# Attention probabilities: split into two 16-bit pieces and transposed by DMA, with the division by the sums moved behind the products with the values

## The chip, the cores and the metric

The program runs on one core of a Trainium2 chip. The metric is the time of one execution on the device in microseconds (us); for the kernel before it is the median of three runs.

## What is computed

The reference is one transformer block on 16 batches of 256 tokens with 256 features, in which attention and feed-forward both read the normalised tokens and both are added to the input:

```
xn = layernorm(x)
q = xn @ Wq;  kv = xn @ Wkv;  k = kv @ Wk;  v = kv @ Wv          # 16 heads of 16 features
scores = q k^T / 4, masked (causal, window 128, first 16 tokens kept)
attn = softmax(scores);  out = (attn @ v) @ Wo
gate, up = xn @ Wg^T, xn @ Wu^T                                   # 2048 units, 4-bit weights, block scales
x = x + out + (gelu(gate) * up) @ Wd^T
```

## The kernel before

The feed-forward weights are decoded once, while the first batch runs, and then stay on the chip. Every operand of a product with weights is held as two 16-bit pieces, a high one and the rest, and a product is three 16-bit matmuls (high times high, high times low, low times high) that add up in one PSUM bank.

A batch is 16 steps. A step is one head of the attention together with one sixteenth (128 units) of the feed-forward. All five engines run programs written out by hand, in which the work of a step stands in a fixed order; counting semaphores tie them together. The work around the batch (projections of the next batch's queries, keys and values, the output projection of the batch before, loads and stores) hangs on certain steps. In the functions called `batch`, `i` is the step, and `n` counts the steps of all batches.

What each engine does in step i of a steady batch:

- TensorE: `scores` of head i (into the one bank `sc_ps`), `gate_up` (12 matmuls into `gu0` or `gu1` in turn), `down` of step i-2 (6 matmuls into `acc`), `transpose_probs` of step i-2: three 128x128 transposes of 32-bit numbers from `probs` into `pT_ps`. At step 10 (first eight heads) and step 2 of the next batch (last eight) comes `attend`: the transposed probabilities times the values, in 32 bits, four heads side by side in four 32-column quadrants, into `o_ps`.
- VectorE: `maxima` (adds the mask, takes the negated maximum of each row, writes `probs`), `twice_gelu` and `gated` of step i-1, `reciprocals` of the row sums, `intermediate_hi` of step i-1, `polynomial` of step i. Pieces of the other work stand between `twice_gelu` and `gated`.
- ScalarE: `exponentials` (two instructions, with the row sums), `squares` of `gu`, `store_pT` (copies `pT_ps` to SBUF), `tanhs`. Work of other kinds stands before `tanhs`.
- GpSimd: `intermediate_lo` of step i-1, then `scale_probs`, which multiplies the probabilities by the reciprocals. In the first batch ScalarE does the scaling, since GpSimd makes the low weight pieces (`weights_lo`).
- SyncE issues all DMAs of a batch: loads of tokens, stores of the result, and the way of queries and keys through DRAM, which lays them out as stacked pieces.

The order of two neighbouring steps is tied by these waits: `scores` of a step needs `maxima` of the step before; `gate_up` needs `gated` of two steps before; `polynomial` needs `squares`, which stand behind `exponentials` on ScalarE, which need `maxima`; and `maxima` of the next step stand behind `polynomial` on VectorE:

```
dve.wait_ge(sq_done, n + 1)        # polynomial
...
pe.wait_ge(inter_done, n - 1)      # gate_up
...
pe.wait_ge(max_done, 2 * n)        # scores
```

Of the kernel before, what the change touches and what calls it, by code (L numbers as in the profile page):

```python
# [41 lines left out]
KEPT = 12  # L42
EPS = 1e-5
# [17 lines left out]
def some(count):  # L61

    return not isinstance(count, int) or count > 0


def layer(nc, x, wq, wkv, wk, wv, wo, packed, scales, out):
    ctx = ExitStack()
    with ctx:
# [36 lines left out]
        v_pad = sb("v_pad", [P, 2, TT, H, 2 * HD])  # L105
        nmax = sb("nmax", [P, 2, TT])

        probs = sb("probs", [P, 4, 3 * P])
        rowsum = sb("rowsum", [P, 4, TT])
        rrow = sb("rrow", [P, 4, TT])  # L110
        pT = sb("pT", [P, KEPT, 3 * P])
        o_hi = sb("o_hi", [P, 2, S], F16)
        o_lo = sb("o_lo", [P, 2, S], F16)
        sq = sb("sq", [P, 2, S])
        poly = sb("poly", [P, 2, S])
        th = sb("th", [P, 2, S])
        gelu = sb("gelu", [P, 2, S])
# [20 lines left out]
        pT_ps = bank("pT_ps")  # L138
# [12 lines left out]
        passed = sem("passed")  # L151
# [7 lines left out]
        v_done, v_stored = sem("v_done"), sem("v_stored")  # L159
# [3 lines left out]
        recip_done, normed = sem("recip_done"), sem("normed")  # L163
        pT_done, pT_stored, pv_done = sem("pT_done"), sem("pT_stored"), sem("pv_done")
# [6 lines left out]
        def alone(eng):  # L171


            eng.sem_inc(passed, 1)
# [9 lines left out]
        def _(sp):  # L184
# [3 lines left out]
            def store_rows(b, par):  # L188


                sp.wait_ge(q_split, b + 1)
                sp.dma_start(q_dram[par].rearrange("p (twice c) n -> p twice (c n)", twice=2),
                             q_pieces[:, :].rearrange("p (one c) t s -> p one (c t s)", one=1).to_broadcast([P, 2, 4 * S])).then_inc(q_rows_stored, 16)
                sp.wait_ge(k_split, b + 1)
                for first_row in range(2):
                    sp.dma_start(k_dram[par, :, first_row:4:2], k_pieces[:, :].rearrange("p c t s -> p c (t s)")).then_inc(k_rows_stored, 16)
# [4 lines left out]
            def load_stacks(b, par):  # L201

                sp.wait_ge(q_rows_stored, 16 * Q_STORES * (b + 1))
                sp.dma_start(q_stack[:, par, :, :], q_dram[par].rearrange("(g o d) c n -> (o d c) g n", o=2, d=HD)).then_inc(q_loaded, 16)
                sp.wait_ge(k_rows_stored, 16 * K_STORES * (b + 1))
                for o in range(2):
                    sp.dma_start(k_stack[64 * o:64 * o + 64, par, o, :, :], stack_rows(k_dram, par)[o]).then_inc(k_loaded, 16)

            def batch(b, par, first, last):
                if not (first or last):  # L210

                    sp.wait_ge(xn_ready, TT * (b + 1))
                    alone(sp)
                    load_tokens(b + 1)

                if some(b):
                    sp.wait_ge(ffn_done, b)
                alone(sp)
                sp.dma_start(x_res[:, :, :], x_tok[b]).then_inc(res_loaded, 16)
                if not first:  # L220
                    if some(b):
                        sp.wait_ge(out_ready, b)
                    alone(sp)
                    sp.dma_start(out_tok[b - 1], o_sb[:, :].rearrange("p (t d) -> p t d", t=TT)).then_inc(out_stored, 16)
                if not last:
                    store_rows(b + 1, 1 - par)

                    if some(STEPS * b):
                        sp.wait_ge(scores_done, STEPS * b)
                    alone(sp)  # L230
                    load_stacks(b + 1, 1 - par)
# [21 lines left out]
            store_rows(0, 0)  # L253
# [11 lines left out]
            for c in range(3, CHUNKS):  # L265
                load_chunk(c)
# [4 lines left out]
            sp.wait_ge(out_ready, B)  # L271
            sp.dma_start(out_tok[B - 1], o_sb[:, :].rearrange("p (t d) -> p t d", t=TT)).then_inc(out_stored, 16)
# [4 lines left out]
        def _(pool):  # L277
# [11 lines left out]
            def norm_tokens(b, t):  # L289

                pool.wait_ge(rstd_done, b + 1)
                if some(b):
                    pool.wait_ge(x_transposed, b)
                alone(pool)
# [9 lines left out]
            def scale_probs(n, i):  # L304
                pool.wait_ge(recip_done, n + 1)
                alone(pool)
                r = i % 4
                nc.gpsimd.tensor_scalar(probs[:, r, 0:P], probs[:, r, 0:P], rrow[:, r, 0:1], 1.0, ALU.mult, ALU.mult)
                nc.gpsimd.tensor_scalar(probs[:, r, P:3 * P], probs[:, r, P:3 * P], rrow[:, r, 1:2], 1.0,  # L309
                                        ALU.mult, ALU.mult).then_inc(normed, 1)  # L310

            def batch(b, par, first, last):
                for i in range(STEPS):
                    n = STEPS * b + i
                    if not (first and i == 0):
                        intermediate_lo(n - 1, (i - 1) % STEPS)
                    if not first:
                        scale_probs(n, i)

                    if i == 1 and not last:  # L320
                        inverse_deviation(b + 1)
                        norm_tokens(b + 1, 0)
                    if i == 2 and not last:
                        norm_tokens(b + 1, 1)
# [6 lines left out]
            nc.gpsimd.memset(v_pad[:, :, :, :, :], 0.0).then_inc(const_ready, 1)  # L331
# [26 lines left out]
            batch(B - 1, 1, False, True)  # L358
            intermediate_lo(STEPS * B - 1, STEPS - 1)


        @block.scalar
        def _(act):
# [15 lines left out]
            def latent_hi(b):  # L379


                if some(b):
                    act.wait_ge(v_done, b)
# [3 lines left out]
            def queries_hi(b):  # L387
                if some(b):
# [4 lines left out]
            def keys_hi(b):  # L393
                if some(b):
# [527 lines left out]
```

## Time and profile before

| | |
|---|---|
| median of 3 runs | 826.16 us (826.11 to 826.24) |
| the profiled execution | 824.63 us |
| its span, first to last instruction | 822.8 us |
| TensorE busy | 93% of the span |
| VectorE, ScalarE, GpSimd busy | 79%, 74%, 52% |

The span of the profile is 1.8 us shorter than the time of the same execution, and that execution is 1.5 us below the median. Step times below are taken inside the span.

### The profile page before, as it was taken

What the parts mean: (1) busy time and instruction counts of PE and PEld (TensorE: products, weight loads), DVE (VectorE), ACT (ScalarE), POOL (GpSimd) and SP (SyncE); (2) the same over time, 40 slices, a digit from 0 to 9 for tenths busy, and PEclk for the clock granted to TensorE, in tenths of its full rate; (3) what the DMA queues carried; (4) which work ended last, traced back from release to release, by engine and by line L of the source; (5) the groups of instructions that cost most, each with busy time, mean ns of one, the idle gap of its engine ahead of it and who ended that gap; (6) DMA issues with size and microseconds to landing.
All of it is one profiled execution on the core that took longest, in us unless ns stands there. A gap on an engine that the chain in (4) does not pass through costs nothing.

```text
span 822.8 us, 22800 instructions
## 1 busy us (share of the span) xinstructions
PE 765.0 (93%) x7584; PEld 668.7 (81%) x7584; DVE 646.4 (79%) x2547; ACT 606.7 (74%) x1980; POOL 427.9 (52%) x808
## 2 busy tenths in 40 slices
PE   2256799999999999999999999999999999999997
PEld 1145588898888889888888889888888988888885
DVE  4588687888878788877878797887878888787875
ACT  2267887877777787877777787877877787877775
POOL 4334544645556464555555555555546555554553
PEclk9589999999999999999999999999999999999999
DMA  3732301303030131303022130303013030402100
GB/s 121 209 99 64 116 16 39 104 15 117 27 108 23 54 91 40 91 28 116 15 90 53 41 103 15 117 27 108 24 43 101 32 99 27 117 15 78 53 14 14
DMA packets 46841, 54.81 MB, mean 67 GB/s; under 512 B 3076, under 2 KB 40452, under 8 KB 46724
## 3 DMA queue, kind: packets, MB, share of 16 engines
q1 hardware_dynamic: 46724, 53.36, 21.7%
q8 instruction: 60, 0.98, 0.5%
q14 instruction: 57, 0.47, 0.2%
HBM read 32.37 MB, written 20.97 MB: 65 GB/s over the span
## 4 chain that ended last, share of the span: by engine, by line
PE 82%; DVE 6%; issue 3%; ACT 3%; DMA 3%; POOL 2%; SPq 1%; DVEq 0%; ACTq 0%; POOLq 0%
PE gu L716 36%; PE acc L716 18%; PE pT_ps L800 9%; PE m L716 8%; PE o_ps L828 6%; PE sc_ps L716 5%; DMA sc<-scales 2%; POOL w_lo L280 1%; DVE probs L596 1%; PE m L736 1%; DMA k_rows<-k_pieces 1%; DVE inter L621 1%; DVE moved L508 1%; DVE i_hi L629 1%; ACT probs L421 1%
## 5 line engine op out<-in xcount | busy, mean ns | idle before, releaser
L301 POOL TENSOR_TENSOR i_lo<-inter,i_hi 128x256 f16<-128x256 f32 x256 | 172.3, 673 | 367.3 <-DVE i_hi L629 367.3
L716 PE MATMUL gu<-xT_hi,w_hi 128*128 128x256 f16 x1024 | 280.9, 274 | 12.4 <-POOL w_lo L280 7.8
L716 PE MATMUL gu<-xT_lo,w_hi 128*128 128x256 f16 x1024 | 280.6, 274 | 0.0
L716 PE MATMUL gu<-xT_hi,w_lo 128*128 128x256 f16 x1024 | 280.6, 274 | 0.0
L596 DVE CUSTOM_DVE_ANT_0 probs<-sc_ps,mask 128x128 f32<-128x128 f32 (+1 forms) x512 | 162.7, 354 | 93.5 <-PE sc_ps L716 89.8
L419 ACT ACTIVATE probs<-probs,nmax 128x128 f32<-128x128 f32 x256 | 102.7, 401 | 99.6 <-DVE nmax L596 89.2
L446 ACT ACTIVATE pT<-pT_ps 128x384 f32<-128x384 f32 x256 | 125.4, 490 | 32.6 <-PE pT_ps L800 29.9
L716 PE MATMUL acc<-w_hi,i_hi 128*128 128x256 f16 x512 | 139.9, 273 | 5.7 <-POOL i_lo L301 5.7
L716 PE MATMUL acc<-w_lo,i_hi 128*128 128x256 f16 x512 | 139.9, 273 | 0.0
L716 PE MATMUL acc<-w_hi,i_lo 128*128 128x256 f16 x512 | 139.9, 273 | 0.0
L800 PE MATMUL pT_ps<-ident,probs 128*128 128x128 f32 x768 | 126.1, 273 | 1.5 <-ACT pT L446 1.5
L421 ACT ACTIVATE probs<-probs,nmax 128x256 f32<-128x256 f32 x256 | 126.3, 493 | 0.0
L439 ACT ACTIVATE th<-poly 128x256 f32<-128x256 f32 x256 | 106.2, 415 | 25.3 <-DVE poly L607 18.8
L716 PEld LDWEIGHTS gu<-xT_hi,w_hi 128*128 128x128 f16 x1024 | 100.5, 98 | 27.0 <-POOL w_lo L280 9.2
L621 DVE SCALAR_TENSOR_TENSOR inter<-gelu,gu 128x256 f32<-128x256 f32 x256 | 106.5, 416 | 14.9 <-issue 0.6
L309 POOL TENSOR_SCALAR probs<-probs,rrow 128x256 f32<-128x256 f32 x240 | 115.8, 482 | 0.0
L613 DVE SCALAR_TENSOR_TENSOR gelu<-th,gu 128x256 f32<-128x256 f32 x256 | 107.1, 418 | 10.4 <-ACT th L439 10.3
L716 PEld LDWEIGHTS gu<-xT_hi,w_lo 128*128 128x128 f16 x1024 | 100.7, 98 | 12.2
L716 PEld LDWEIGHTS gu<-xT_lo,w_hi 128*128 128x128 f16 x1024 | 100.7, 98 | 11.5
L607 DVE SCALAR_TENSOR_TENSOR poly<-sq,gu 128x256 f32<-128x256 f32 x256 | 105.8, 413 | 0.5
L716 PE MATMUL sc_ps<-k_stack,q_stack 128*128 128x128 f16 (+1 forms) x512 | 85.0, 248 | 20.1 <-DMA k_stack<-k_rows 16.7
L800 PEld LDWEIGHTS pT_ps<-ident,probs 128*128 128x128 f32 x768 | 92.1, 141 | 4.8 <-issue 0.9
(76 smaller groups left out, 1243.4 us busy)
## 6 DMA issues: line engine op xcount, KB each, us to landing
q_rows<-q_pieces SPq DMA_DIRECT2D x16, 512.0 KB, 3.1
k_rows<-k_pieces SPq DMA_DIRECT2D x32, 256.0 KB, 2.9
k_stack<-k_rows SPq DMA_DIRECT2D x32, 256.0 KB, 4.2
q_stack<-q_rows SPq DMA_DIRECT2D x15, 512.0 KB, 4.0
x_in<-x SPq DMA_DIRECT2D x16, 256.0 KB, 4.6
x_res<-x SPq DMA_DIRECT2D x16, 256.0 KB, 2.8
out<-o_sb SPq DMA_DIRECT2D x16, 256.0 KB, 2.1
pk<-packed SPq DMA_DIRECT2D x8, 384.0 KB
```

The lines of the kernel that those rows point to most:

```text
L301: nc.gpsimd.tensor_tensor(i_lo[:, i % 4, :], inter[:, i % 2, :], i_hi[:, i % 4, :], ALU.subtract).then_inc(i_split, 1)
L309: nc.gpsimd.tensor_scalar(probs[:, r, P:3 * P], probs[:, r, P:3 * P], rrow[:, r, 1:2], 1.0, ALU.mult, ALU.mult).then_inc(normed, 1)
L419: nc.scalar.activation(probs[:, r, 0:P], probs[:, r, 0:P], ACT.Exp, bias=nmax[:, m, 0:1], scale=-1.0, accum_out=rowsum[:, r, 0:1])
L421: nc.scalar.activation(probs[:, r, P:3 * P], probs[:, r, P:3 * P], ACT.Exp, bias=nmax[:, m, 1:2], scale=-1.0, accum_out=rowsum[:, r, 1:2]) ...
L439: nc.scalar.activation(th[:, i % 2, :], poly[:, i % 2, :], ACT.Tanh, scale=GELU_SLOPE * MLP_DOWN).then_inc(th_done, 1)
L446: nc.scalar.activation(pT[:, n % KEPT, :], pT_ps[:, 0:3 * P], ACT.Copy).then_inc(pT_stored, 1)
L596: nc.vector.tensor_tensor_reduce(out=probs[:, r, c0:c1], in0=sc_ps[:, c0:c1], in1=mask[:, c0:c1], scale=-1.0 / HD ** 0.5, scalar=3e38, op0 ...
L607: nc.vector.scalar_tensor_tensor(out=poly[:, i % 2, :], in0=sq[:, i % 2, :], scalar=1.0, in1=gu[i % 2][:, 0:S], op0=ALU.add, op1=ALU.mult) ...
L613: nc.vector.scalar_tensor_tensor(out=gelu[:, i % 2, :], in0=th[:, i % 2, :], scalar=1.0, in1=gu[i % 2][:, 0:S], op0=ALU.add, op1=ALU.mult) ...
L621: nc.vector.scalar_tensor_tensor(out=inter[:, i % 2, :], in0=gelu[:, i % 2, :], scalar=0.5 * MLP_DOWN * MLP_DOWN, in1=gu[i % 2][:, S:2 * S ...
L716: op = nc.tensor.matmul(out_, w, m, start=begin and j == 0, stop=end and j == len(terms) - 1, skip_group_check=loose)
L800: op = nc.tensor.transpose(pT_ps[:, P * c:P * c + P], probs[:, i % 4, P * c:P * c + P], ident[:, :])
```

## The change

Each head's probabilities stay undivided after the exponential. ScalarE writes their high 16-bit piece and GpSimd the low one, side by side as one tile of 128 x 768, and SyncE issues one DMA transpose a head, which lays all six 128x128 blocks into `pT`. The values `v_pad` become two 16-bit pieces too, and `attend` becomes three 16-bit products. The row sums of all heads of a batch are kept; once a batch their reciprocals are taken, widened to 512 columns (`widen`, GpSimd), transposed by TensorE into the bank that the probabilities' transposes leave (`spread_sums`, bank `r_ps`), copied to SBUF by ScalarE (`spread_kept_here`), and multiplied into the attention output on VectorE (`normed`). The low piece of that output moves from VectorE to GpSimd (`attention_lo`). The other work of a batch moves by about two steps: the next batch's projections stand two steps earlier (`late` keeps the first batch as it was), the statistics of the tokens nearly a batch earlier, the second `attend` from step 2 to 4, `project` from 5 to 8, the first `attend` from 10 to 12. The four buffers of the gelu become one (`chain`), and increments of a semaphore that nobody waits for (`alone`) go.

```
+            def transpose_pieces(n):
+                sp.wait_ge(p_split, n + 1)
+                if n >= KEPT:
+                    sp.wait_ge(pv_done, (n - KEPT) // 8 + 1)
+                sp.dma_start_transpose(pT[:, n % KEPT, :, :], p_pieces[:, n % PIECES, :]).then_inc(pT_loaded[n % PIECES], 16)
...
-            def scale_probs(n, i):
-                pool.wait_ge(recip_done, n + 1)
...
+            def pieces_lo(n):
+                pool.wait_ge(p_hi_done, n + 1)
+                r = n % PIECES
+                nc.gpsimd.tensor_tensor(p_pieces[:, r, 3 * P:], probs[:, n % 3, :], p_pieces[:, r, 0:3 * P],
+                                        ALU.subtract).then_inc(p_split, 1)
...
+            def pieces_hi(n):
+                if n >= PIECES:
+                    act.wait_ge(pT_loaded[n % PIECES], pieces_moved(n % PIECES, n))
+                act.wait_ge(exp_done, n + 1)
+                hi_piece(p_pieces[:, n % PIECES, 0:3 * P], probs[:, n % 3, :], 1.0, p_hi_done)
...
-            def store_pT(b, i):
-                n = STEPS * b + i
-                if n >= KEPT:
-                    act.wait_ge(pv_done, (n - KEPT) // 8 + 1)
-                act.wait_ge(pT_done, n + 1)
-                nc.scalar.activation(pT[:, n % KEPT, :], pT_ps[:, 0:3 * P], ACT.Copy).then_inc(pT_stored, 1)
...
+            def normed(b):
+                dve.wait_ge(pv_done, TILES * (b + 1))
+                dve.wait_ge(spread_kept, b + 1)
+                if b > 0:
+                    dve.wait_ge(o_split, b)
+                nc.vector.tensor_tensor(o_norm[:, :], o_ps[:, :], spread[:, :], ALU.mult).then_inc(o_normed, 1)
...
-            def transpose_probs(n, i):
-                pe.wait_ge(normed, n + 1)
-                if some(n):
-                    pe.wait_ge(pT_stored, n)
-                for c in range(3):
-                    op = nc.tensor.transpose(pT_ps[:, P * c:P * c + P], probs[:, i % 4, P * c:P * c + P], ident[:, :])
-                op.then_inc(pT_done, 1)
...
             def attend(b, par, tile):
-                pe.wait_ge(pT_stored, STEPS * b + 8 * tile + 8)
+                for r in range(PIECES):
+                    pe.wait_ge(pT_loaded[r], pieces_moved(r, STEPS * b + 8 * tile + 8))
...
+                        for vp, pp in ((0, 0), (0, 1), (1, 0)):
```

On TensorE, where the second `attend` of a batch stood before, the rows were these (`m` and `sc_ps` are PSUM banks):

```order
L800 MATMUL pT_ps<-ident,probs 128x128 x3
L828 MATMUL o_ps<-pT,v_pad 32x256 x4
L828 MATMUL o_ps<-pT,v_pad 32x128 x4
L828 MATMUL o_ps<-pT,v_pad 32x256 x4
L828 MATMUL o_ps<-pT,v_pad 32x128 x4
L716 MATMUL sc_ps<-k_stack,q_stack 128x128
L716 MATMUL sc_ps<-k_stack,q_stack 128x256
```

and at step 4 of the changed kernel they are these:

```order
L897 MATMUL o_ps<-pT,v_pad 32x256 x12
L897 MATMUL o_ps<-pT,v_pad 32x128 x12
L897 MATMUL o_ps<-pT,v_pad 32x256 x12
L897 MATMUL o_ps<-pT,v_pad 32x128 x12
L780 MATMUL m<-xT_hi,aw_hi 128x256
```

The three transposes at the end of the step are gone, the products with the values are three times as many in 16 bits, and the latent projection follows them at once.

On ScalarE, a plain step before:

```order
L419 ACTIVATE probs,rowsum<-probs,nmax 128x128
L421 ACTIVATE probs,rowsum<-probs,nmax 128x256
L434 ACTIVATE sq<-gu 128x256
L446 ACTIVATE pT<-pT_ps 128x384
L439 ACTIVATE th<-poly 128x256
```

and now, at the step that also holds the high piece of the keys:

```order
L472 ACTIVATE probs,rowsum<-probs,nmax 128x128
L474 ACTIVATE probs,rowsum<-probs,nmax 128x256
L486 ACTIVATE chain<-gu 128x256
L411 ACTIVATE p_pieces<-probs 128x384
L411 ACTIVATE k_pieces<-m 128x512
L491 ACTIVATE chain<-chain 128x256
```

The copy of the transposes of two steps before gives way to the high piece of this step's probabilities, of the same width and in the same place.

On SyncE's queue, a steady batch now reads so; before, the transposes were not there:

```order
L223 DMA_TRANSPOSE pT<-p_pieces 128x6x128 x7
L228 DMA x_res<-x 128x2x256
L223 DMA_TRANSPOSE pT<-p_pieces 128x6x128 x2
L192 DMA x_in<-x 128x2x256
L223 DMA_TRANSPOSE pT<-p_pieces 128x6x128 x3
L197 DMA q_rows<-q_pieces 256x1x1024
L223 DMA_TRANSPOSE pT<-p_pieces 128x6x128 x2
L232 DMA out<-o_sb 128x2x256
L203 DMA k_rows<-k_pieces 256x1x512 x2
L211 DMA q_stack<-q_rows 128x4x512
L223 DMA_TRANSPOSE pT<-p_pieces 128x6x128 x2
L216 DMA k_stack<-k_rows 64x4x512 x2
```

A transpose waits in this one queue behind the loads and stores that stand ahead of it, and they behind it.

## Rows read from the trace of the kernel before

**Rows 1.** The page: TensorE's busy time, and the chain that ended last, by engine

```profile
PE 765.0 (93%) x7584; PEld 668.7 (81%) x7584; DVE 646.4 (79%) x2547; ACT 606.7 (74%) x1980; POOL 427.9 (52%) x808
...
PE 82%; DVE 6%; issue 3%; ACT 3%; DMA 3%; POOL 2%; SPq 1%; DVEq 0%; ACTq 0%; POOLq 0%
```

**Rows 2.** By stretch: length; busy us of PE, PEld, DVE, ACT, POOL; clock; DMA share

```profile
37.07:108.14 71.07, 50.38 (x419) 39.53 (x417) 55.65 (x174) 51.56 (x155) 29.77 (x24) 0.92 0.31 92
108.14:768.16 660.02, 659.32 (x6637) 583.04 (x6635) 534.40 (x2200) 511.20 (x1696) 355.90 (x713) 1.00 0.21 63
...
768.16:812.24 44.08, 43.44 (x440) 38.06 (x437) 34.94 (x147) 33.55 (x114) 23.68 (x49) 1.00 0.05 14
812.24:822.80 10.56, 5.41 (x62) 3.68 (x62) 3.12 (x6) 2.02 (x5) 1.85 (x4) 1.00 0.08 26
```

**Rows 3.** The chain in batch 2: start, duration, what

```profile
207.37 1.31 PE gu L716 x12
208.68 0.66 PE acc L716 x6
209.34 0.33 PE pT_ps L800 x3
209.66 1.44 PE o_ps L828 x32
...
213.66 0.16 PE sc_ps L716 x2
...
216.12 0.48 PE m L736 x4
...
222.82 0.66 PE m L716 x6
```

**Rows 4.** Groups of instructions: busy us, mean ns, idle before

```profile
L301 POOL TENSOR_TENSOR i_lo<-inter,i_hi 128x256 f16<-128x256 f32 x256 | 172.3, 673 | 367.3 <-DVE i_hi L629 367.3
...
L446 ACT ACTIVATE pT<-pT_ps 128x384 f32<-128x384 f32 x256 | 125.4, 490 | 32.6 <-PE pT_ps L800 29.9
...
L280 POOL TENSOR_TENSOR w_lo<-wf,w_hi 128x1536 f16<-128x1536 f32 x8 | 25.1, 3140 | 14.3 <-ACT w_hi L365 14.3
...
L527 DVE SCALAR_TENSOR_TENSOR o_lo<-o_ps,o_hi 128x512 f16<-128x512 f32 x16 | 10.9, 683 | 3.1 <-ACT o_hi L365 3.1
```

**Rows 5.** VectorE in time order, one plain step of batch 15

```profile
788.67 0.28 DVE L596 CUSTOM_DVE_ANT_0 probs<-sc_ps,mask 128x128 f32<-128x128 f32 x1
...
790.36 0.17 DVE L602 RECIPROCAL rrow<-rowsum 128x2 f32<-128x2 f32 x1 [0.18 <-ACT probs L421]
...
790.65 0.41 DVE L607 SCALAR_TENSOR_TENSOR poly<-sq,gu 128x256 f32<-128x256 f32 x1
791.04 0.29 DVE L596 CUSTOM_DVE_ANT_0 probs<-sc_ps,mask 128x128 f32<-128x128 f32 x1
```

**Rows 6.** ScalarE in time order, the same step

```profile
789.34 0.40 ACT L419 ACTIVATE probs<-probs,nmax 128x128 f32<-128x128 f32 x1
...
789.75 0.49 ACT L421 ACTIVATE probs<-probs,nmax 128x256 f32<-128x256 f32 x1
...
790.24 0.36 ACT L434 ACTIVATE sq<-gu 128x256 f32<-128x256 f32 x1
```

**Rows 7.** DMA: the queue (packets, MB, share), and issues with time to landing

```profile
q1 hardware_dynamic: 46724, 53.36, 21.7%
...
x_in<-x SPq DMA_DIRECT2D x16, 256.0 KB, 4.6
...
out<-o_sb SPq DMA_DIRECT2D x16, 256.0 KB, 2.1
```

**Rows 8.** The chain in batch 0

```profile
62.78 3.07 POOL w_lo L280
...
91.59 0.29 ACT probs L428
91.88 0.40 ACT probs L429
```

More of the change, by code:

```diff
@@ L58, in head_of, with column_of @@
     return 8 * (group // 2) + 2 * quadrant + group % 2
-def some(count):
-    return not isinstance(count, int) or count > 0
+def column_of(step):
+    half, slot = divmod(step, 8)
+    return 8 * half + 2 * (slot % 4) + slot // 4
 def layer(nc, x, wq, wkv, wk, wv, wo, packed, scales, out):
@@ new lines, in load_residual, with store_out @@
+            def load_residual(b):
+                if b > 0:
+                    sp.wait_ge(ffn_done, b)
+                sp.dma_start(x_res[:, :, :], x_tok[b]).then_inc(res_loaded, 16)
+            def store_out(b):
+                sp.wait_ge(out_ready, b + 1)
+                sp.dma_start(out_tok[b], o_sb[:, :].rearrange("p (t d) -> p t d", t=TT)).then_inc(out_stored, 16)
+            def batch(b, par, first, last):
+                late = 2 if first else 0
+                for i in range(STEPS):
+                    if STEPS * b + i > 0:
+                        transpose_pieces(STEPS * b + i - 1)
+                    if first and i in (2, 4, 6):
+                        load_chunk(i // 2 + 4)
+                    if i == 3:
+                        load_residual(b)
+                    if i == 5 and b + 2 < B:
+                        sp.wait_ge(xn_ready, TT * (b + 2))
+                        load_tokens(b + 2)
+                    if i == 10 and not first:
+                        store_out(b - 1)
+                    if not last:
+                        if i == 8 + late:
+                            store_queries(b + 1, 1 - par)
+                        if i == 10 + late:
+                            store_keys(b + 1, 1 - par)
+                            load_queries(b + 1, 1 - par)
+                        if i == 12 + late:
+                            load_keys(b + 1, 1 - par)
@@ L631, in batch @@
             def batch(b, par, first, last):
+                late = 2 if first else 0
                 for i in range(STEPS):
@@ L705, in _ @@
             intermediate_hi(end, at)
-            attention_lo(B - 1)
+            reciprocals(B - 1)
             add_ffn(B - 1)
+            normed(B - 1)
             add_attention(B - 1)
@@ L793, in gate_up, with spread_sums @@
                 op.then_inc(gu_done, 1)
[L795 to L801 removed]
+            def spread_sums(b):
+                pe.wait_ge(widened, b + 1)
+                if b > 0:
+                    pe.wait_ge(out_ready, b)
+                for half in range(2):
+                    for tt in range(TT):
+                        c0 = S * half + P * tt
+                        w0 = S * tt + P * half
+                        op = nc.tensor.transpose(r_ps[:, c0:c0 + P], spread[:, w0:w0 + P], ident[:, :])
+                op.then_inc(spread_done, 1)
             def down(b, i):
@@ L844, in batch @@
             def batch(b, par, first, last):
+                late = 2 if first else 0
                 for i in range(STEPS):
```

349 lines of the change are left out of this document (181 added, 168 removed).

## The prediction

> **What bounds the kernel now.** The page comes first: TensorE is busy 93% of the span and holds 82% of the chain that ended last [rows 1]. Busy time by stretch shows where this holds. Rows 2 are four stretches: batch 0 with the decoding of the weights, batches 1 to 14, batch 15, and what follows its last step; 37.1 us of start lie before them. In batches 1 to 14, 660.02 us or 47.14 us a batch, TensorE is idle 0.7 us in all, at the full granted clock. There every microsecond taken from TensorE is one gained, until another engine or a chain of waits ends last. VectorE is busy 534.40/14 = 38.2 us a batch and ScalarE 36.5, so the next bounds are near.
>
> The chain in one batch then shows what a step costs TensorE: scores 0.16, gate and up 1.31, down 0.66, the transposes of the probabilities 0.33; the products with the values take 1.44 twice a batch [rows 3]. Last comes the time order of VectorE and ScalarE in a plain step, for the loop between them that today hides behind TensorE. The maxima start at 788.67; the exponentials at 789.34 and 789.75, the squares at 790.24 [rows 6]; the polynomial follows at 790.65, and behind it in program order the next maxima, at 791.04 [rows 5]. That is 2.37 us, against 2.46 of TensorE's plain step. The change leaves this loop: only the reciprocal between goes, which waits 0.18 us for the exponential. If that frees about 0.06 us (an estimate: the polynomial still waits for the squares), the loop takes 2.31.
>
> **TensorE's sum.** Out go 16 x 0.33 = 5.28 us a batch. In come four 32-bit transposes of the widened sums, the same shape as those of the tokens, 0.48 [rows 3]. The products with the values: today two odd/even rounds, each in two passes (the row counts 32 matmuls where the program issues 16), over 256 and 128 columns, four quadrants side by side: 1,536 columns in 1.44 us, 0.94 ns a column. A 16-bit matmul of 256 columns costs 1.31/12 = 0.109 us, 0.43 ns a column [rows 3]. The new ones are two rounds x three products x 384 = 2,304 columns: 0.98 us at the 16-bit pace and 2.16 us at today's. I take 1.10, near the lower end, since a column is the same 16-bit pass as in the other products and the quadrants stay. A batch becomes 47.14 - 5.28 - 2 x 0.34 + 0.48 = 41.7 us.
>
> **The other engines.** ScalarE swaps a copy of 384 columns for a copy of 384 columns, 490 ns [rows 4]: nothing from size; it reads SBUF instead of PSUM, and the 256-column exponential out of SBUF takes 0.49 [rows 6], so neither a gain nor a loss over a tenth. It gains one copy of 512 columns a batch (about 0.6) and loses as much in the values' copies. VectorE loses 16 reciprocals of 0.17 and gains two instructions on the values' low pieces, about 0.42 each by the polynomial's row; `normed` and the low piece that leaves are both 512 columns, 683 ns [rows 4]. GpSimd's low piece of 384 columns: between 673 ns at 256 and 3,140 at 1,536 lies 1.93 ns a column, so 0.92 us; GpSimd spends 367 us waiting for the feed-forward's high piece [rows 4], which hides it. If that cover went, 0.92 + 0.67 us a step would still fit in 2.6.
>
> **Loop and TensorE together.** VectorE has some 0.3 us of slack in a plain step (38.2 us a batch, 6 of it work for neighbouring batches, leaves 2.0 of 2.31). A 683 ns instruction adds about 0.4 to its step, one ahead of the maxima 0.7, two in one step 1.0. By the new places that is 4 us a batch, the loop's sum 16 x 2.31 + 4 = 41, as long as TensorE's. Their long steps differ, though: TensorE's are 4, 8 and 12 (3.9, 3.9, 3.2 us), the loop's 2, 5, 9 and 12. Step by step the loop is longer in six plain steps by 0.18, and by 0.3, 0.1, 0.4, 0.6 and 0.4 at 2, 5, 7, 9 and 13. If TensorE carries none of that into its long steps, a batch takes 41.7 + 2.9 = 44.6; if all of it, 41.7. TensorE can run ahead little, because scores wait for the maxima before and gate and up for `gated` of two steps before. I take two thirds: 43.6.
>
> **The transposes.** The trace of before has none. One moves 128 x 768 16-bit numbers, 196.6 KB. Lower bound, by bytes: the queue moved 53.36 MB in 21.7% of 16 engines' 822.8 us [rows 7], 299 GB/s, so 0.66 us. Upper bound, by packets: 46,724 in that time are 61 ns each on one of 16 engines; were each 256-byte row of a block a packet, 768/16 x 61 ns = 2.9 us. If rows were cut finer no row gives an upper end. I take the lower end's side, about 1 us, because the source rows are contiguous and most packets of that queue are not large either (1.1 KB on average). A batch's plain transfers fill 0.21 x 47.14 = 9.9 us of the 16 engines [rows 2], so up to (43.6 - 9.9)/16 = 2.1 us a transpose is hidden. As to delay: three buffers give 3 x 2.7 = 8 us from one high piece to the one that overwrites it; 0.5 and 0.92 go to the pieces, 6.5 stay for issue and landing, and plain transfers of 256 KB land in 2.1 to 4.6 us [rows 7]. SyncE waits in order, but what it waits for at steps 3, 5, 8, 10 and 12 was made a step earlier. Behind a late landing stands ScalarE's high piece, and behind that the tanh and the next exponentials.
>
> By the Trainium skill, "DMA: Bandwidth & Descriptors", section "Latency and other measured facts", a DMA transpose reached 261 GB/s in one kernel; that would be 0.75 us each, the hidden case, and no run here shows it yet. The skill's "VectorE: DVE Perf Modes", section "The three transpose paths", speaks against the change: it gives 1,309 ns for a 16-bit 128x128 block by DMA against 390 on TensorE, and names TensorE first. Were its figure the pace of each of the six blocks, a head would cost 7.9 us and the kernel some 2,200; the trace here has TensorE's side alone, 0.33 us for three 32-bit blocks.
>
> **The ends.** Batch 0 (71.07 us): its first half runs at the pace of the decoding, where GpSimd's 3.07 us a chunk is on the chain [rows 8]; unchanged, since the low piece of the probabilities is ready early. In its second half ScalarE's chain holds the two scaling instructions, 0.29 + 0.40 [rows 8], which go: six steps would give 4.1, I take 3, so 68. Batch 15 (44.08): TensorE alone 44.08 - 5.28 - 0.68 + 0.48 = 38.6, with the loop 40. The rest (10.56) grows: after the last exponential come high piece, low piece, a landing (0.5 + 0.92 + about 2.5), later `normed` and GpSimd's low piece (0.7 + 1.2), against reciprocal, scaling, transposes, copy and VectorE's low piece (about 2.8): +3, so 13.6.
>
> **The sum.** 37.1 + 68 + 14 x 43.6 + 40 + 13.6 = 769.1 of span; 1.8 us around it and 1.5 to the median give **772 us**. The likeliest case's own range, 41.9 to 45.2 a batch, is 748 to 795.
>
> **Rivals.**
> - TensorE alone bounds (41.7 a batch, batch 15 38.6): 741 us, reached to 748. For it: it never waits today. Against it: the loop's 2.31 exceeds its plain step of 2.13. Chance 0.09.
> - New waits eat most of the gain. From step 8 to 12 the transposes share the queue with the stores and loads of queries and keys; if four of them land late and cost 3 us a batch, or the products with the values take 2.16 us (2.1 a batch), it is 800 to 814, up to 823. Against it: the 6.5 us. Chance 0.14.
> - No change: within 0.2% (1.7 us, about what a measurement of this kernel tells from none). Only by accident: 0.02.
> - Slower: the DMA engines become the bound. It decides at (47.14 - 9.9)/16 = 2.33 us a transpose. At 2.9 us a batch takes 16 x 2.9 + 9.9 = 56.3, and the sum is 37 + 71 + 14 x 56.3 + 48 + 14 = 958, so about 960 us, more if rows are cut finer. For it: nothing in the trace shows into how many packets a transpose is cut, and 256 of them come. Chance 0.15.
>
> The forecast keeps 0.60. The range of 744 to 815 leaves out the slower and the unchanged case and the outer parts of the first two rivals, 0.2 in all. Faster 0.83, same 0.02, slower 0.15.
>
> **What would show it.** Right: TensorE idle 2 us or so a batch, in plain steps, until `inter` or the maxima; the distance of two maxima 2.3 us in plain steps; products with the values 1.1 us; the transposes' landing under 6 us, no wait of ScalarE's `p_pieces` for `pT`. Wrong: DMA share above 0.8 and ScalarE waiting on `pT` at every step (slower), or the products with the values near 2 us, or TensorE without idle time at 41.7 a batch.

## The result, and the profile after

The changed kernel takes 817.58 us (median of 4 runs, 817.20 to 818.91) against 826.13 for the kernel before in the same session: a ratio of 0.990, with a 95% interval of 0.988 to 0.992. It is faster by 8.5 us. The forecast was 772 and its range ended at 815, so the gain is a sixth of the one forecast. The profiled execution has a span of 817.1 us; all terms below are taken inside it.

First the page: busy time by engine, the DMA queue (packets, MB, share of 16 engines), the chain that ended last by engine, two groups (busy us, mean ns, idle before), and the transposes' time from issue to landing.

```profile
PE 711.2 (87%) x7392; PEld 589.4 (72%) x7392; DVE 653.4 (80%) x2339; ACT 592.8 (73%) x1932; POOL 485.1 (59%) x616
...
q1 hardware_dynamic: 251524, 103.72, 62.8%
...
DVE 27%; PE 19%; ACT 17%; issue 13%; DMA 13%; POOL 7%; SPq 4%; DVEq 0%; ACTq 0%; POOLq 0%
...
L332 POOL TENSOR_TENSOR p_pieces<-probs,p_pieces 128x384 f16<-128x384 f32 x256 | 235.2, 919 | 22.6 <-ACT p_pieces L411 22.6
...
L411 ACT ACTIVATE p_pieces<-probs 128x384 f16<-128x384 f32 x256 | 130.9, 511 | 25.6 <-DMA pT<-p_pieces 25.0
...
pT<-p_pieces SPq DMA_TRANSPOSE x256, 2.9
```

TensorE held 82% of the chain before [rows 1]; now it holds 19%, and VectorE, ScalarE, DMA and bare issue time share the rest. No engine bounds the whole kernel any more; the engines wait for each other in turn.

By stretch (batch 0, batches 1 to 14, batch 15, the rest; the columns are those of [rows 2]):

```profile
37.62:115.31 77.69, 48.46 (x390) 36.11 (x389) 61.79 (x166) 43.45 (x125) 47.26 (x43) 0.86 0.53 123
115.31:759.47 644.16, 608.98 (x6473) 511.02 (x6471) 534.72 (x2010) 505.49 (x1679) 391.26 (x514) 1.00 0.67 132
759.47:800.60 41.13, 39.09 (x426) 32.66 (x424) 34.97 (x133) 34.01 (x115) 26.39 (x35) 1.00 0.52 91
800.60:817.10 16.50, 7.98 (x76) 5.24 (x76) 3.54 (x8) 1.67 (x4) 3.59 (x5) 0.57 0.17 40
```

Against [rows 2]: batch 0 is 6.6 us longer, batches 1 to 14 are 15.9 shorter (46.01 a batch against 47.14), batch 15 is 3.0 shorter, the rest 5.9 longer. TensorE is idle 2.5 us a batch.

VectorE in time order, one plain step of batch 8:

```profile
440.67 0.28 DVE L653 CUSTOM_DVE_ANT_0 probs<-sc_ps,mask 128x128 f32<-128x128 f32 x1
...
442.63 0.42 DVE L660 SCALAR_TENSOR_TENSOR chain<-chain,gu 128x256 f32<-128x256 f32 x1
442.96 0.28 DVE L653 CUSTOM_DVE_ANT_0 probs<-sc_ps,mask 128x128 f32<-128x128 f32 x1
```

From maxima to maxima it is 2.29 us (forecast 2.31), with the polynomial right ahead of the second. The same distance, for every step, is the measure of the experiments: the time from a step's first maxima row to the next step's, as the median over batches 1 to 14. In the changed kernel the sixteen are 2.87, 2.89, 2.29, 2.85, 3.76, 3.13, 2.55, 2.68, 3.64, 3.28, 2.29, 2.37, 3.10, 2.37, 3.47, 2.30.

Step 14 should be a plain one and takes 3.47. What delays it is the high piece of step 13, which stands on ScalarE ahead of step 14's exponentials. The chain of waits there, with two rows of step 4 ahead of it:

```profile
445.23 1.48 PE gu L780 x12
...
447.37 1.10 PE o_ps L897 x48
...
470.17 5.96 DMA pT<-p_pieces
476.15 0.53 ACT p_pieces L411
```

Gate and up take 1.48 us after a wait, against 1.31 in a stream [rows 3]. TensorE starts again from an idle stretch 7.6 times a batch in this trace, and at 0.17 us each that is 1.3 of the 1.8 us by which its busy time, 43.5 us a batch, exceeds the sum's 41.7; the rest was not traced. The products with the values take 1.10 as forecast. ScalarE's high piece of step 13 waits for the transpose of step 10, three buffers back, which lands at 476.13; it waits so in each of the batches 1 to 14, 1.5 us on average. GpSimd's low piece of step 10, and then SyncE's queue in time order, show why the transpose is late:

```profile
467.48 0.92 POOL L332 TENSOR_TENSOR p_pieces<-probs,p_pieces 128x384 f16<-128x384 f32 x1
```

```profile
466.27 1.21 SPq L223 DMA_TRANSPOSE pT<-p_pieces  x1
467.53 0.58 SPq L232 DMA_DIRECT2D out<-o_sb  x1
468.17 1.24 SPq L203 DMA_DIRECT2D k_rows<-k_pieces  x2
469.45 0.62 SPq L211 DMA_DIRECT2D q_stack<-q_rows  x1
470.17 2.65 SPq L223 DMA_TRANSPOSE pT<-p_pieces  x2
472.88 2.05 SPq L216 DMA_DIRECT2D k_stack<-k_rows  x2
```

SyncE needs 1.21 us to issue one transpose, twice the 0.6 of a plain transfer. The store, the keys' stores and the queries' load stand ahead of two transposes, which are then issued over 2.65 us and land beside 1 MB of queries and keys. So step 10's piece, ready at 468.40, stands 1.8 us in the queue, and its transpose then takes 6.0 us to land, against a median of 2.9. The medians of batches 1 to 14 are 1.78 and 5.83 at step 10, and 0.03 and about 2.8 at most others. The high piece would have gone at 474.56 and goes at 476.15: taking away either delay alone, 1.8 or some 3 us, would have hidden the landing. That is an estimate by subtraction; e4 bears out the first half.

In the list of waits (us in total, times, longest) that is the third of these rows. The two above it are TensorE waiting for VectorE's `gated`, for which it waited little before; the last comes up below.

```profile
PEld gu L780 <- DVE inter L674: 56.2, 116, 3.0
PE gu L780 <- DVE inter L674: 37.1, 62, 2.7
...
ACT p_pieces L411 <- DMA pT<-p_pieces: 25.0, 20, 3.0
...
DVE probs L653 <- POOL p_pieces L332: 17.1, 13, 2.0
```

### The profile page after: what moved, and what is told of

Read it like the earlier page. It is cut to its first block, busy times and chain, and to the rows that moved or that the text cites. A ratio compares the mean times of both kernels' runs of the same rounds, so it can differ in the third digit from the quotient of the medians.

```text
span 817.1 us, 21787 instructions
## 1 busy us (share of the span) xinstructions
PE 711.2 (87%) x7392; PEld 589.4 (72%) x7392; DVE 653.4 (80%) x2339; ACT 592.8 (73%) x1932; POOL 485.1 (59%) x616
## 4 chain that ended last, share of the span: by engine, by line
DVE 27%; PE 19%; ACT 17%; issue 13%; DMA 13%; POOL 7%; SPq 4%; DVEq 0%; ACTq 0%; POOLq 0%
DMA pT<-p_pieces 10%; PE gu L780 7%; DVE probs L653 7%; DVE inter L674 5%; DVE chain L666 4%; ACT probs L474 4%; ACT probs L472 4%; PE acc L780 3%; DVE chain L660 3%; PE r_ps L780 3%; POOL i_lo L325 3%; PE m L780 3%; PE o_ps L897 2%; ACT p_pieces L411 2%; DVE i_hi L682 2%
## 5 line engine op out<-in xcount | busy, mean ns | idle before, releaser
L780 PE MATMUL gu<-xT_hi,w_hi 128*128 128x256 f16 x1024 | 283.3, 277 | 46.4 <-DVE inter L674 37.1
L332 POOL TENSOR_TENSOR p_pieces<-probs,p_pieces 128x384 f16<-128x384 f32 x256 | 235.2, 919 | 22.6 <-ACT p_pieces L411 22.6
L491 ACT ACTIVATE chain<-chain 128x256 f32<-128x256 f32 x256 | 105.6, 413 | 76.2 <-DVE chain L660 71.7
L411 ACT ACTIVATE p_pieces<-probs 128x384 f16<-128x384 f32 x256 | 130.9, 511 | 25.6 <-DMA pT<-p_pieces 25.0
L666 DVE SCALAR_TENSOR_TENSOR chain<-chain,gu 128x256 f32<-128x256 f32 x256 | 107.5, 420 | 26.0 <-ACT chain L491 24.5
L674 DVE SCALAR_TENSOR_TENSOR inter<-chain,gu 128x256 f32<-128x256 f32 x256 | 105.9, 414 | 14.7 <-POOL i_lo L325 0.5
L660 DVE SCALAR_TENSOR_TENSOR chain<-chain,gu 128x256 f32<-128x256 f32 x256 | 106.8, 417 | 6.9 <-ACT chain L486 2.1
L682 DVE CAST i_hi<-inter 128x256 f16<-128x256 f32 x256 | 83.1, 325 | 27.2 <-DVE inter L674 1.4
L486 ACT ACTIVATE chain<-gu 128x256 f32<-128x256 f32 x256 | 92.3, 361 | 1.6 <-PE gu L780 1.6
```

Source lines behind the costliest of these rows:

```text
L332: nc.gpsimd.tensor_tensor(p_pieces[:, r, 3 * P:], probs[:, n % 3, :], p_pieces[:, r, 0:3 * P], ALU.subtract).then_inc(p_split, 1)
L411: nc.scalar.activation(dst, src, ACT.Copy, scale=scale).then_inc(done, 1)
L491: nc.scalar.activation(chain[:, i % 2, :], chain[:, i % 2, :], ACT.Tanh, scale=GELU_SLOPE * MLP_DOWN).then_inc(th_done, 1)
L660: nc.vector.scalar_tensor_tensor(out=chain[:, i % 2, :], in0=chain[:, i % 2, :], scalar=1.0, in1=gu[i % 2][:, 0:S], op0=ALU.add, op1=ALU.m ...
L666: nc.vector.scalar_tensor_tensor(out=chain[:, i % 2, :], in0=chain[:, i % 2, :], scalar=1.0, in1=gu[i % 2][:, 0:S], op0=ALU.add, op1=ALU.m ...
L674: nc.vector.scalar_tensor_tensor(out=inter[:, i % 2, :], in0=chain[:, i % 2, :], scalar=0.5 * MLP_DOWN * MLP_DOWN, in1=gu[i % 2][:, S:2 * ...
```

## Experiments

All are edits of the changed kernel, timed against the kernel before, which took 825.5 to 826.3 us beside them. The table has the median of the timed runs, the ratio with its 95% interval, and from the profiles a batch (batches 1 to 14) and the distances of steps 14, 15 and 0 with their sum, since a wait that goes at one of them tends to come back at the next.

| kernel | median us | ratio | a batch | step 14 | step 15 | step 0 | sum |
|---|---|---|---|---|---|---|---|
| changed | 817.58 | 0.990 (0.988 to 0.992) | 46.01 | 3.47 | 2.30 | 2.87 | 8.64 |
| e1 | 798.64 | 0.967 (0.965 to 0.968) | 44.70 | 2.29 | 2.30 | 2.84 | 7.43 |
| e2 | 822.05 | 0.994 (0.991 to 0.997) | 46.22 | 2.96 | 2.21 | 2.98 | 8.15 |
| e3 | 802.64 | 0.971 (0.970 to 0.973) | 44.88 | 2.29 | 2.51 | 2.64 | 7.44 |
| e4 | 815.79 | 0.988 (0.985 to 0.991) | 45.49 | 2.30 | 3.44 | 2.30 | 8.04 |
| e5 | 812.61 | 0.983 (0.980 to 0.986) | 46.12 | | | | |
| e6 | 805.06 | 0.974 (0.972 to 0.977) | 45.00 | 2.29 | 2.93 | 2.31 | 7.53 |
| e7 | 818.24 | 0.990 (0.987 to 0.993) | 45.87 | 2.59 | 2.20 | 2.97 | 7.76 |
| e8 | 791.11 | 0.957 (0.955 to 0.960) | 43.97 | 2.29 | 2.89 | 2.31 | 7.49 |
| e9 | 801.34 | 0.970 (0.969 to 0.972) | 44.68 | 2.29 | 2.30 | 2.84 | 7.43 |
| e10 | 791.37 | 0.959 (0.957 to 0.960) | 43.91 | 2.29 | 2.29 | 2.84 | 7.42 |
| e11 | 787.13 | 0.953 (0.951 to 0.955) | 43.93 | 2.29 | 2.30 | 2.84 | 7.43 |
| e12 | 783.92 | 0.950 (0.948 to 0.951) | 43.43 | 2.30 | 2.30 | 2.30 | 6.90 |

### What the transposes cost: e1 and e3

e1 issues no transposes after the first batch:

```
             def transpose_pieces(n):
...
+                if n >= STEPS:
+                    return
```

> Leaves out the DMA transposes after batch 0 (the products with the values read batch 0's tiles again), and with them the waits on them; everything else stands. Theory (two causes): in batches 1 to 14, 46.0 us each in the changed kernel, about 1.2 us a batch is the late landing of the transposes that stand among the queries' and keys' transfers, and the rest of the missing gain is that TensorE and the loop of VectorE and ScalarE take turns as the longer one in a step. So 44.6 to 44.9 us a batch stay, 14 x 1.2 = 17 us less, with some 3 us at the end: 796 to 801 us. Rival (the transposes' own rate, 1.2 us of SyncE and 1.3 us of the DMA engines each, is what bounds the changed kernel): without them a batch falls to TensorE's own sum, 41.7 to 42.5 us, and the time to 755 to 768 us.

It took 798.64. Batches 1 to 14 in its profile:

```profile
114.25:740.10 625.85, 607.40 (x6473) 509.78 (x6471) 537.00 (x2011) 507.72 (x1679) 392.57 (x514) 1.00 0.21 66
```

They fall by 1.31 us a batch, with the DMA share back at 0.21, and of the sixteen medians only step 14's moves by more than 0.04. So all that the transposes cost in these batches is that one wait; the share of the DMA engines costs nothing besides, and the 44.70 that is left has nothing to do with them. One batch stands out: batch 13 of the changed kernel takes 48.28 us against 44.67 in e1. Its step 14 takes 5.05; TensorE is idle there for 2.7 us up to 709.8, and its granted clock is 0.50 from 710.7 to 714.1. The other thirteen lose 1.13 each. e3 keeps them and gives them six buffers:

```
-PIECES = 3
+PIECES = 6
```

> Six buffers for the pieces of the probabilities in place of three, so that ScalarE's high piece waits for a transpose six heads back. Theory (late landings cost 1.2 us a batch through that wait): steps 13 to 15 lose their 3.4 to 3.7 us outliers, 44.7 to 44.9 us a batch, 799 to 804 us. Rival (the transposes' rate bounds): buffers change nothing, 816 to 819 us.

At 802.64 it came out as expected: the wait at step 14 was one for a buffer. Against e1 step 15 is 0.21 longer and step 0 is 0.20 shorter.

### Whether the order on ScalarE makes the loop: e2 and e7

From the second batch on the squares stand ahead of the exponentials, in e7 with the buffers of e6 as well:

```
+                    if first:
-                    exponentials(n, i)
+                        exponentials(n, i)
                     squares(n, i)
+                    if not first:
+                        exponentials(n, i)
```

> ScalarE does the squares of a step before its exponentials from batch 1 on, so that the loop maxima, exponentials, squares, polynomial, next maxima is cut: the polynomial no longer waits for the exponentials. Theory (this loop, 2.29 us in a plain step of the changed kernel, is the longer one in the plain steps): they fall towards VectorE's own work of about 2.15 us, 0.1 us or a little more in some eight steps a batch, 804 to 808 us. Rival (the plain steps are set by the transposes or by TensorE): 816 to 819 us, no change.

> As the one before, with the squares ahead of the exponentials from batch 1 on. Theory (the loop through the exponentials sets the plain steps, and the second experiment lost its gain only through the late landings that three buffers turn into waits): plain steps 2.15 in place of 2.29 us with nothing longer elsewhere, 0.8 to 1.0 us a batch less than four probability buffers alone, 783 to 789 us. Rival (the later exponentials push the pieces and the tanh, so the other steps grow as much): 795 to 800 us or more.

Both missed (822.05 and 818.24); e7 went the way of its rival, further than that said. The plain step did fall, from 2.29 to 2.13, which is TensorE's own, but in e2 steps 0, 3, 7 and 11 grew by 0.1 to 0.6, and step 14 fell by only 0.5. In e2's list of waits a new row stands, ScalarE waiting for TensorE, beside the known one of TensorE waiting for VectorE:

```profile
ACT chain L486 <- PE gu L783: 74.1, 152, 3.4
PEld gu L783 <- DVE inter L677: 62.3, 121, 1.6
```

The squares now wait for `gate_up` of the same step, the exponentials behind them too, and `gate_up` waits for `gated`. As these rows read, the loop through VectorE was traded for one through TensorE.

### Loads that come too late instead: e4, e6 and e9

e4 spreads the loads and stores (queries' load at step 11, the keys' two halves at 12 and 13, the store of the result at 15):

```
-                    if i == 10 and not first:
+                    if i == (10 if last else 15) and not first:
...
-                        if i == 12 + late:
-                            load_keys(b + 1, 1 - par)
+                        if i in (12 + late, 13 + late):
+                            load_keys(b + 1, 1 - par, i - 12 - late)
```

> Same buffers, but SyncE issues the loads and stores of steps 10 to 12 over steps 10 to 15: keys stored at 10, queries loaded at 11, keys loaded half at 12 and half at 13, the output stored at 15. Theory (a transpose lands late because it stands behind about 1.3 MB of these): most of the 1.2 us a batch goes, 801 to 808 us. Rival (the wait has nothing to do with the other transfers): 816 to 819 us; and if the keys come too late for the next batch, slower than 818 us with a wait of the scores for them.

It missed. Step 14 is plain, step 15 is 1.1 us longer: the theory held at the first, the second half of the rival at the other. In e4 the transpose of step 11 still takes 5.2 us to land, with 0.03 in the queue, and that of step 10 takes 3.2 with 0.5 (medians); the high pieces wait for transposes twice in the whole run, 1.5 us in all, where the changed kernel has 20 waits and 25.0. The chain at the end of one such batch, and then SyncE's queue:

```profile
617.60 2.60 issue
620.20 0.34 PE sc_ps L781 x2
```

```profile
614.61 0.61 SPq L216 DMA_DIRECT2D k_stack<-k_rows  x1
```

The scores of the next batch wait 2.60 us; the second half of its keys was issued at 614.61 and took 5.5 us to land. e6 has six buffers of pieces and four of probabilities:

```
-        probs = sb("probs", [P, 3, 3 * P])
+        probs = sb("probs", [P, 4, 3 * P])
...
-                if n > 2:
-                    dve.wait_ge(p_split, n - 2)
+                if n > 3:
+                    dve.wait_ge(p_split, n - 3)
```

> Six buffers for the pieces as in the third experiment, and four buffers for the probabilities in place of three, so that the maxima wait for GpSimd's low piece of three heads back instead of two. Theory (after GpSimd's norm of the tokens at steps 14 and 15 the maxima wait 1.3 us for a late low piece): step 0 falls from 2.8 to 2.3 us, 0.4 us a batch, 795 to 799 us. Rival (GpSimd late by itself holds the feed-forward's low piece as well, so the wait moves there): 801 to 803 us.

It missed, near its rival (801 to 803): step 0 becomes plain and step 15 takes it back. In e6 the scores of step 0 start 0.09 us behind the landing of the keys in every batch from 1 on (477.10 behind 477.00 for batch 9), so here too step 15 ends with the wait for the keys. e9 adds to e6 the keys' stores and loads ahead of the transpose of their step, the queries' load a step later and the store of the result at step 14:

```
+                    if not last and i == 10 + late:
+                        store_keys(b + 1, 1 - par)
+                    if not last and i == 12 + late:
+                        load_keys(b + 1, 1 - par)
...
-                    if i == 10 and not first:
+                    if i == (10 if last else 14) and not first:
```

> Six buffers for the pieces, four for the probabilities, and on SyncE the keys' stores and loads ahead of the transpose of their step, the queries' load at 11, the output's store at 14. Theory (four probability buffers alone gained nothing, since the last step of a batch grew from 2.5 to 2.9 us: the next batch's scores waited for the keys' load): both step 0 and step 15 fall to 2.3 us, 44.1 to 44.3 us a batch, 790 to 794 us. Rival (the transfers are so dense that whatever is issued last lands late): some other step grows, 800 to 805 us.

At 801.34 it missed too, inside its rival's range but for another cause than that gave. Step 15 is plain again and step 0 is back at 2.84. GpSimd around the end of a batch of e9, and VectorE beside it:

```profile
517.23 0.69 POOL L313 TENSOR_TENSOR rstd<-ve,minus_half 128x2 f32<-128x2 f32 x1
518.02 0.56 POOL L320 TENSOR_SCALAR xn<-x_in,nm,rstd 128x256 f32<-128x256 f32 x1
518.55 1.04 POOL L333 TENSOR_TENSOR p_pieces<-probs,p_pieces 128x384 f16<-128x384 f32 x1
519.55 0.67 POOL L326 TENSOR_TENSOR i_lo<-inter,i_hi 128x256 f16<-128x256 f32 x1
520.21 0.55 POOL L320 TENSOR_SCALAR xn<-x_in,nm,rstd 128x256 f32<-128x256 f32 x1
520.73 0.91 POOL L333 TENSOR_TENSOR p_pieces<-probs,p_pieces 128x384 f16<-128x384 f32 x1
```

```profile
520.82 0.97 DVE L683 CAST i_hi<-inter 128x256 f16<-128x256 f32 x1
```

GpSimd has no gap over 0.1 us from 517.23 to 521.64: the normalization of a coming batch's tokens at steps 14 and 15 makes it the bound there, and VectorE's `i_hi`, 0.29 us elsewhere, takes 0.97 beside it. That would be why e1, e3 and e9 share a sum of 7.43 or 7.44 over the three steps; e12 tests it.

### Whether TensorE carries anything: e8 and e10

e8 is e3 with two of the six products of `down` in a step:

```
-                    op = product(acc[:, D * tt:D * tt + D], pieces(hidden, w), begin=i == 0 and tt == 0,
+                    op = product(acc[:, D * tt:D * tt + D], pieces(hidden, w)[:1], begin=i == 0 and tt == 0,
```

> Six buffers, and of the six matmuls of the down projection in a step only the two of the high pieces are left (the low pieces are left out), 0.44 us less of TensorE in every step, 7.0 us a batch. Theory (a step costs the longer of TensorE's work and the loop): only TensorE's long steps 4, 8 and 12 and a little of 6 fall, some 1.3 us a batch, 780 to 785 us; plain steps stay at 2.29 us. Rival (TensorE still bounds all of it, as before the change): 7 us a batch, about 705 us.

```profile
115.40:731.04 615.64, 518.53 (x5575) 422.26 (x5573) 531.49 (x2010) 504.91 (x1680) 393.15 (x515) 1.00 0.70 138
```

TensorE's busy time falls by 6.2 us a batch against e3 (604.76/14 to 518.53/14) and the batch by 0.90. Steps 4, 6, 8 and 12 shorten by 0.43, 0.25, 0.44 and 0.16; the plain ones stay at 2.29, and step 7 lengthens by 0.17. Steps 15 and 0 change places, as in e6: 0.38 longer and 0.33 shorter. The size expected was larger (1.3 us a batch, 780 to 785), the direction and the steps were right: TensorE sets the time in its long steps alone. e10 takes e9 and moves the next batch's projections by one step, so that TensorE's long pieces fall on steps that VectorE makes long as well (one of eight such places):

```
-                        if i == 4 + late:
+                        if i == 5 + late:
```

> As the one before, and the tokens' low piece at step 4 in place of 3, the latent projection with its pieces and the two query products with theirs one step later, so that VectorE's longer steps fall on TensorE's. Theory (a step costs the longer of the two): steps 3 to 8 together 17.9 in place of 18.6 us, 0.6 to 0.8 us a batch, 8 to 11 us below the kernel before it in this list. Rival (the order of this work does not matter, since the sums are the same): within 3 us of it.

```profile
116.54:731.30 614.76, 602.46 (x6474) 511.93 (x6472) 544.04 (x2010) 504.09 (x1679) 391.95 (x514) 1.00 0.69 139
```

It does the same work as e9 in 0.77 us a batch less: steps 3 to 8 go from 18.62 us in all to 17.79, the rest stand. As these steps read, two long pieces at one step cost the longer, at two steps they cost both. All eight places moved at once: steps 3, 4 (which loses the latent projection) and 5 shorten by 0.41, 0.65 and 0.35, steps 6, 7 and 8 lengthen by 0.24, 0.10 and 0.24; what each move is worth by itself was not tried.

### The ends: e5 and e11

e5 gives GpSimd 2 of the 384 columns of the low piece in the first batch:

```
-                nc.gpsimd.tensor_tensor(p_pieces[:, r, 3 * P:], probs[:, n % 3, :], p_pieces[:, r, 0:3 * P],
+                width = 2 if n < STEPS else 3 * P
+                nc.gpsimd.tensor_tensor(p_pieces[:, r, 3 * P:3 * P + width], probs[:, n % 3, 0:width], p_pieces[:, r, 0:width],
```

> The changed kernel, but in batch 0 GpSimd subtracts only the first two columns of each head's low piece (the rest of the low pieces of that batch stay zero). Theory (in batch 0 VectorE's decoding instructions take 0.7 us longer each when GpSimd's low piece runs beside them): the pairs of steps go from 10.9 back to 9.6 us, batch 0 from 77.7 to about 71, the time to 810 to 813 us. Rival (batch 0 is longer because the weight chunks' loads stand behind transposes in SyncE's queue): pairs stay at 10.9 us, 816 to 819 us.

It came out as expected; batch 0 is 71.4 us. VectorE's decoding in the changed kernel, GpSimd at that time, and VectorE in e5:

```profile
68.11 2.45 DVE L565 SCALAR_TENSOR_TENSOR wf<-value,sc 128x1536 f32<-128x1536 f16 x1 [1.68 <-POOL w_lo L305]
...
71.58 1.70 DVE L551 TENSOR_SCALAR moved<-pk 128x768 int32<-128x768 int32 x2
```

```profile
68.03 0.92 POOL L332 TENSOR_TENSOR p_pieces<-probs,p_pieces 128x384 f16<-128x384 f32 x1
...
71.48 0.92 POOL L332 TENSOR_TENSOR p_pieces<-probs,p_pieces 128x384 f16<-128x384 f32 x1
```

```profile
67.31 1.76 DVE L567 SCALAR_TENSOR_TENSOR wf<-value,sc 128x1536 f32<-128x1536 f16 x1 [1.68 <-POOL w_lo L305]
70.08 1.02 DVE L553 TENSOR_SCALAR moved<-pk 128x768 int32<-128x768 int32 x2
```

Each low piece starts with a decoding instruction and lengthens it by 0.69 and 0.68 us. A chunk's period, from `wf` to `wf`, is 10.93 us with them (68.11 to 79.04) and 9.56 without (67.31 to 76.87), as before the change.

e11 is e10 with 16 and 22 matmuls into a free bank while TensorE waits after the last batch:

```
+            pe.wait_ge(inter_done, STEPS * B - 1)
+            for _ in range(16):
+                product(gu[0][:, 0:S], [(w_hi[:, 0, 0, GATE, 0:P], xT_hi[:, 1, 0, :])])
```

> As the one before, with 38 matmuls of no use behind the last batch (into a free bank, where TensorE waits). Theory (TensorE's waits behind the last step let the granted clock fall to half, so that its work there takes 6.3 in place of 3.3 us): the rest behind batch 15 falls by 2 to 3 us. Rival (the rest is set by the other engines' chain): no difference.

TensorE after the last step in the changed kernel (in brackets its idle time before, and what ended it), the stretches on both sides of 802.80 with the columns of [rows 2], and then TensorE in e11:

```profile
801.01 0.28 PE L780 MATMUL acc<-w_hi,i_hi 128*128 128x256 f16 x1 [1.30 <-POOL i_lo L325]
...
803.85 1.11 PE L867 MATMUL r_ps<-ident,spread 128*128 128x128 f32 x4 [2.01 <-POOL spread L339]
...
806.17 2.11 PE L897 MATMUL o_ps<-pT,v_pad 128*32 128x256 f16 x48
```

```profile
801.85:802.80 0.95, 0.00 (x0) 0.00 (x0) 0.80 (x3) 0.00 (x0) 0.22 (x1) 1.00 0.00 0
802.80:817.10 14.30, 7.15 (x70) 4.73 (x70) 2.08 (x3) 1.23 (x2) 2.15 (x3) 0.50 0.12 32
```

```profile
774.02 0.66 PE L868 MATMUL r_ps<-ident,spread 128*128 128x128 f32 x4 [0.27 <-POOL spread L340]
...
775.26 1.17 PE L898 MATMUL o_ps<-pT,v_pad 128*32 128x256 f16 x48
```

The granted clock was 0.57 in the last stretch of the changed kernel: 1.00 up to 802.80 and 0.50 from there. TensorE had waited 1.30 us for GpSimd's last piece of the feed-forward, worked for 0.83, and then waited 2.01 for the widened sums; the clock fell inside this second wait. From the last maxima to the end e10 takes 18.80 us at 0.61 and e11 15.54 at 1.00, 3.3 us less where 2 to 3 were expected.

### Out of the crowded steps: e12

e11 with the statistics (VectorE) at steps 8 and 10, `rstd` (GpSimd) at 11 and both halves of `xn` at 12. The expectation speaks of the attention output; what moves is the normalization of a coming batch's tokens.

```
-                        if i >= 14:
-                            norm_tokens(b + 2, i - 14)
+                        if i == 12:
+                            norm_tokens(b + 2, 0)
+                            norm_tokens(b + 2, 1)
```

> The kernel of e11 with GpSimd's normalization of the attention output (statistics, rstd and both halves of the normalized tokens) spread over steps 8 to 12 of a batch instead of 14 and 15. If the 2.84 us of step 0 (against 2.3 of a plain step) come from the low pieces that wait behind the normalization on GpSimd at the batch's end, step 0 falls to about 2.3 and a batch loses 0.4 to 0.5 us: 779 to 782 us. Rival: GpSimd's long instructions hold up the low pieces wherever they stand, so the loss moves to steps 11 to 13: 785 to 789 us.

```profile
119.34:727.40 608.06, 600.29 (x6474) 514.56 (x6472) 538.54 (x2011) 505.20 (x1679) 390.82 (x514) 1.00 0.70 140
```

Step 0 is plain, a batch loses 0.50 us, and GpSimd's low pieces no longer hold up the maxima. The total fell by 3.2, not by 5 to 8, since batch 0 grew by 2.7 (78.4 to 81.1): by 0.7 at step 8, where the statistics now stand, and by 1.2 at step 15. At that step the first scores of batch 1 wait for keys that land 5.6 us after the step's maxima, against 4.6 in e11; why they come later was not tried. At 783.92 it is the fastest of all, 5% below the kernel before.

## Why the prediction was wrong

The forecast of span was 37.1 + 68 + 14 x 43.6 + 40 + 13.6 = 769.1; measured were 37.6 + 77.7 + 14 x 46.01 + 41.1 + 16.5 = 817.1. Of the 48 us, 33.7 lie in batches 1 to 14, 9.7 in batch 0, 2.9 in the rest, 1.1 in batch 15 and 0.5 ahead of batch 0.

- **TensorE's sum** held where rows show it, apart from the restarts: the products with the values take 1.10 us, and step 4 measures 3.76 (forecast 3.9), step 8 3.64 (3.9), step 12 3.10 (3.2). Where TensorE alone sets a step, in e2's plain ones, it is 2.13 as forecast.
- **The loop** held: 2.29 for 2.31. So did the prices of the pieces: 919 ns for 0.92 us, 511 for 490.
- **"I take two thirds: 43.6" failed.** With no transposes (e1) a batch still takes 44.70. Of that, 0.5 is the normalization at the batch's end (e12), not in the forecast at all; the 44.2 left is near the 44.6 that the prediction gave for nothing carried. e8 and e10 show the mechanism: 6.2 us taken from TensorE are worth 0.9, and putting long steps of two engines together is worth 0.8.
- **"6.5 stay for issue and landing" failed** at one step of sixteen, for 1.31 us a batch (e1). Rival two named the place and the kind, the queue at steps 8 to 12. That its 800 to 823 held the time is partly luck: its size was wrong (three late landings and one wait of some 1.3 us, not four that cost 3), and it left out the rest of the loss. Two things were missing from the budget: 1.8 us in SyncE's queue behind the issues of plain transfers, and some 3 us more in flight beside the queries' and keys' loads. Issue and landing of step 10 take 7.6 us together.
- **The transposes themselves** cost the DMA engines (0.628 x 817.1 - 0.217 x 822.8)/256 = 1.31 us each, for about 1 forecast and 2.1 that could be hidden. The page's packets rose by 204,800, or 800 a transpose; in the trace these are 768 of 256 bytes and 32 of 4. So the upper bound's 768 packets came true; its 61 ns did not: 1.31 x 16/800 is 26 ns. The slower rival fell by that. By the Trainium skill, "DMA: Bandwidth & Descriptors", section "Latency and other measured facts", 261 GB/s were reached in one kernel; here 196.6 KB in 1.31 us are 150 GB/s, and the measurement decides. The Trainium skill's 1,309 ns a block ("VectorE: DVE Perf Modes", section "The three transpose paths") is not the pace of this form: all six blocks of a head land in 2.9 us.
- **Batch 0, "unchanged, since the low piece is ready early", failed.** The piece was early, but it ran beside VectorE's decoding and lengthened it; e5 puts that at 6.3 us of the 9.7. The gain of 3 in the second half came only in part: in e5 steps 10 to 14 take 17.1 us against 18.6 before, and step 15 gives 1.6 back (3.86 against 2.30). In e5 that step ends with the wait of the first scores of batch 1 for the keys, whose second load was issued at 105.12:

```profile
105.12 3.89 DMA k_stack<-k_rows
...
109.11 0.33 PE sc_ps L782 x2
```

In the changed kernel these keys land at 114.72 and GpSimd's last low piece of the batch, behind the normalization, ends at 115.20, so both hold step 15 up.

- **The rest, 13.6, was 2.9 short.** The terms were counted at the full clock; at half of it the last products take 2.11 us against 1.17, and e11 shows that the clock alone is worth 3.3 us.
- One sum of the prediction is off beside the point: the 741 us of its first rival is the span; with the 3.3 us that the forecast adds it is 744.

GpSimd's cover, "which hides it", held in the plain steps. At the batch's end GpSimd was full, and in batch 0 the piece cost time on VectorE, an engine whose term it was not in.

## What to carry to other kernels

When the engine that bounds a kernel is relieved, sum the next loop step by step and take the longer of the two in each step; assume that nothing is carried over until the trace shows slack, and then move long pieces of different engines to the same step. A DMA that takes over an engine's work has three prices: the DMA engines' time, the time in flight, beside the transfers that run with it, against the number of buffers, and the issuing queue's own time, in program order with what stands ahead of it. A wait taken away at one step is only gained when the steps behind it have been looked at: here part of it came back behind the keys' load, and then behind GpSimd.

## What the hardware showed that was not expected

- SyncE is held 1.21 us by the issue of one DMA transpose of 128 x 768 16-bit numbers, against about 0.6 for a plain transfer of 256 to 512 KB.
- Three kinds of VectorE instructions that read and write SBUF grew by about 0.7 us when GpSimd's low piece of 0.92 us started with them: `wf` from 1.76 to 2.45, a pair of `moved` from 1.02 to 1.70 (both back in e5), and `i_hi` from 0.29 to 0.97. Not all did: the statistics of the tokens, which read SBUF too, stayed at 0.41 beside it, and so did the polynomial, which reads PSUM, at 0.42.
- TensorE's granted clock fell from 1.00 to 0.50, the level of 1.2 GHz, at 802.8 us and stayed there to the end; ahead of that stand waits of 1.30 and 1.0 us with 0.83 us of matmuls between. In the kernel before it was 1.00 in the last stretch [rows 2].
